# Where the second half's routing stands: from ahead of the first half's experts into their first quads

## The chip, the cores and the metric

The kernel runs on one core of a Trainium2 chip. The metric is the time of one execution on the device in microseconds, as the median of several runs; the profile shows one more execution, taken by the hardware profiler.

## What is computed

A layer norm over channels, a convolution in the frequency domain with a residual, and then a mixture of experts over 8192 tokens of 64 channels. The part that the change touches is the second one: each token picks 2 of 16 experts.

```python
logits = jnp.einsum('bsd,de->bse', x, gate_w) + gate_b
probs = jax.nn.softmax(logits, axis=-1)
top_probs, top_idx = jax.lax.top_k(probs, 2)
top_probs = top_probs / jnp.sum(top_probs, axis=-1, keepdims=True)
dispatch = jnp.sum(jax.nn.one_hot(top_idx, n_experts, dtype=x.dtype) * top_probs[..., None], axis=-2)
h1 = jnp.einsum('bsd,edh->bseh', x, w1)
h2 = jnp.einsum('bsd,edh->bseh', x, w2)
hidden = jax.nn.silu(h1) * h2
expert_out = jnp.einsum('bseh,eho->bseo', hidden, w3)
return jnp.einsum('bseo,bse->bso', expert_out, dispatch)
```

`x` there is the layer norm of each token, and the result is added to the token.

## The kernel before

The kernel is written by hand for each engine, with semaphores; the order on an engine is the order of the code. The tokens are worked in two halves of 32 tiles of 128. For each half:

- Routing: `route(k)` on DVE finds the two largest logits of each token (masks in `chosen`), ACT takes one exponential, and `weights(k)` makes the two weights.
- Places: PE counts each expert's tokens from the masks (`counts_for`), sums ranks (`ranks_for`) and addresses (`places_for`); DVE rounds, picks and adds between them (`sort_places`), and `past_of`, `owners_for` and `owners_of` give the expert of each block of 125 sorted rows.
- Sorting, 16 steps a half, two tiles a step: DVE makes one-hots (`one_hots`, L1257 and L1260), PE multiplies them with the tokens' rows (`sort_pair`, L886) and transposes them for later (`turn_first`, `turn_later`, L894), ACT copies both out (`sorted_out`, `hott_out`), and POOL scatters the sorted rows to device memory with an indirect DMA (L1429).
- Experts: the sorted rows are 97 blocks in 25 quads of 4 blocks; two quads are an octet. SP loads an octet (L448), PE transposes it (`transpose_tokens`, L944), ACT copies it (`tokens_out`), and each quad goes through `up` (L977, L978), `gate` on ACT, `product` on DVE (L1342) and, two quads later, `down` (L990), `y_out` on ACT (L645) and a store by SP (L454). DVE also fetches the experts' weights of a quad two quads ahead into a ring of four (`fetch`, L1332). Quads are numbered 0 to 49 over both halves.
- Return: POOL gathers each token's expert rows (L1435), DVE and ACT weigh and split them, PE adds them to the tokens with the transposed one-hots (L1008), and SP stores the result (L432). Half 0's return runs in half 1's quads, half 1's return stands at the end.

Before, half 1's routing stands among half 0's one-hots (after step 7 of 16), its places behind the last one, and 2 of its 16 sorts ahead of half 0's experts; the other 14 sorts are spread over quads 0 to 18 by `sorts_in`. The buffers `y_parts` lie where the sorted rows were; POOL zeroes them (L1448) when all scatters have landed.

## Time and profile before

| | us |
|---|---|
| median of 3 runs (363.59 to 366.25) | 365.81 |
| the profiled execution | 368.36 |
| its span, first to last instruction | 366.1 |

In the profile PE is busy 275.4 us (75% of the span), DVE 243.9 (67%), ACT 208.6 (57%) and POOL 98.6 (27%); the mean granted clock of TensorE is 0.804 of full speed. Matmuls overlap in the engine, so PE's busy time is no measure of its peak. The convolution part lasts until about 80 us of the span, half 0's sorting begins at about 102, its experts at 156, half 1's experts at 235, and half 1's return fills the time from about 330 on.

### The profile page before, as it was taken

Reading aid. Unit: us, or ns where it says so; the run is one execution under the profiler, and the core shown is the slowest. Engines: PE = TensorE matmul, PEld = TensorE weight load, DVE = VectorE, ACT = ScalarE, POOL = GpSimd, SP = SyncE. Lnnn points to the kernel's source line nnn. Section 1 sums busy time; section 2 is a strip of 40 time slices with the busy share of each in tenths; the row PEclk is TensorE's granted clock in tenths of the full one; section 3 lists DMA queues with packets and bytes.
Section 4 is the critical chain, followed back from the end, with each engine's and each line's share of the span. In section 5 each row is a group of like instructions: output and inputs, shape, how many; then the busy total and the mean of one; then the engine's idle time right before and its main releaser. Section 6 shows DMA issues by size and latency. Waiting matters only on the chain.

```text
span 366.1 us, 8278 instructions
## 1 busy us (share of the span) xinstructions
PE 275.4 (75%) x2819; PEld 232.1 (63%) x2819; DVE 243.9 (67%) x658; ACT 208.6 (57%) x486; POOL 98.6 (27%) x96
## 2 busy tenths in 40 slices
PE   3969675857646457379999997893889789854695
PEld 3928354757234334278988897793878788853484
DVE  1982754579799977959878857332576666615585
ACT  4868844664046474357888784242657556623374
POOL 2008065331026253111222134023123220007550
PEclk9967995555655587569999998566999989995879
DMA  7996333331012020403444543244345442233451
GB/s 216 348 229 253 121 120 121 123 123 44 0 38 90 20 90 36 148 23 103 120 135 109 136 124 89 56 111 126 76 120 136 110 130 75 59 90 92 134 149 57
DMA packets 43343, 40.99 MB, mean 112 GB/s; under 512 B 26804, under 2 KB 38160, under 8 KB 42664
## 3 DMA queue, kind: packets, MB, share of 16 engines
q1 hardware_dynamic: 39976, 29.97, 28.0%
q0 software_dynamic: 3168, 10.50, 9.3%
q8 instruction: 24, 0.39, 0.5%
q14 instruction: 15, 0.12, 0.1%
q10 hardware_dynamic: 160, 0.01, 0.0%
HBM read 20.52 MB, written 19.95 MB: 111 GB/s over the span
## 4 chain that ended last, share of the span: by engine, by line
PE 48%; DVE 25%; ACT 8%; issue 8%; DMA 6%; SPq 2%; another core or an unknown queue 2%; POOL 1%; DVEq 0%; ACTq 0%; POOLq 0%
PE banks L990 12%; PE banks L977 7%; PE banks L978 6%; PE banks L1008 5%; DVE tok L1260 4%; DMA w_raw<-in_L_ffn_w 4%; PE banks L944 4%; DVE xs L1353 3%; PE banks L886 3%; PE banks L775 2%; DVE tok L1257 2%; PE banks L894 2%; PE banks L1000 2%; DVE xs L1346 2%
## 5 line engine op out<-in xcount | busy, mean ns | idle before, releaser
L1342 DVE SCALAR_TENSOR_TENSOR power<-banks,fold 128x500 f32<-128x500 f32 (+1 forms) x50 | 33.1, 662 | 52.3 <-ACT fold L638 34.2
L1429 POOL DMA_INDIRECT sorted_x<-xs,addr x32 | 34.2, 1070 | 100.4 <-ACT xs L602 97.5
L990 PE MATMUL banks<-w_all,power 128*125 x388 | 56.2, 292 | 6.6 <-ACT filt L645 5.6
L1435 POOL DMA_INDIRECT xs<-sorted_y,back x32 | 31.6, 989 | 99.3 <-DMA sorted_y<-filt 50.4
L990 PEld LDWEIGHTS banks<-w_all,power 128*125 128x125 f32 x388 | 50.8, 205 | 8.7 <-issue 7.5
L602 ACT CAST xs<-banks 128x384 f16<-128x384 f32 x64 | 27.6, 450 | 38.9 <-PE banks L886 36.6
L653 ACT CAST xs<-xs 64x320 f16<-64x320 f32 x64 | 29.2, 456 | 32.1 <-DVE xs L1346 16.1
L1332 DVE COPY work<-w_all 128x512 uint16 (+1 forms) x194 | 39.5, 266 | 7.9 <-issue 7.9
L977 PE MATMUL banks<-shared,work 128*128 128x125 f16 x291 | 42.0, 232 | 3.6 <-ACT shared L630 2.3
L978 PE MATMUL banks<-shared,work 128*128 128x125 f16 x291 | 41.9, 230 | 0.0
L886 PE MATMUL banks<-shared,tok 128*64 128x131 f16 x320 | 24.9, 282 | 18.9 <-DVE tok L1260 18.0
L1353 DVE TENSOR_TENSOR xs<-xs 64x320 f16<-64x320 f32 x64 | 31.0, 484 | 5.5 <-ACT xs L653 4.5
L638 ACT ACTIVATE fold<-banks 128x500 f32<-128x500 f32 (+1 forms) x50 | 29.3, 586 | 8.5 <-PE banks L978 7.1
L630 ACT COPY shared<-banks 128x500 f16<-128x500 f16 (+1 forms) x50 | 25.8, 567 | 14.2 <-PE banks L944 13.9
L977 PEld LDWEIGHTS banks<-shared,work 128*128 128x128 f16 x291 | 30.4, 106 | 5.2 <-ACT shared L630 2.7
L886 PEld LDWEIGHTS banks<-shared,tok 128*64 128x64 f16 x320 | 17.4, 166 | 25.8 <-DVE tok L1260 20.6
L1260 DVE SCALAR_TENSOR_TENSOR tok<-perm,local,tok 128x320 f16<-128x320 f16 x64 | 32.1, 541 | 0.0
L978 PEld LDWEIGHTS banks<-shared,work 128*128 128x128 f16 x291 | 30.6, 105 | 0.0
L944 PE MATMUL banks<-ident,w_raw 100*128 100x100 f16 (+1 forms) x250 | 17.2, 221 | 11.6 <-issue 11.3
L944 PEld LDWEIGHTS banks<-ident,w_raw 100*128 100x128 f16 (+1 forms) x250 | 14.0, 107 | 13.8 <-issue 13.0
L1346 DVE TENSOR_TENSOR xs<-xs,w_loc 128x320 f32<-128x320 f32 x32 | 15.6, 489 | 10.2 <-DMA xs<-sorted_y,back 9.7
L894 PE MATMUL banks<-ident,tok 128*128 128x128 f16 x160 | 18.1, 257 | 0.0
(190 smaller groups left out, 564.6 us busy)
## 6 DMA issues: line engine op xcount, KB each, us to landing
sorted_x<-zeros SPq DMA_DIRECT2D x2, 3125.0 KB
w_raw<-sorted_x SPq DMA_DIRECT2D x24, 250.0 KB
sorted_y<-filt SPq DMA_DIRECT2D x24, 125.0 KB
sorted_y<-enh SPq DMA_DIRECT2D x24, 125.0 KB
w_raw<-in_L_ffn_w SPq DMA_DIRECT2D x5, 512.0 KB, 16.4
xs<-in_x SPq DMA_DIRECT2D x8, 256.0 KB, 5.6
out<-cen_sq SPq DMA_DIRECT2D x8, 256.0 KB
shared<-in_t_fwd SPq DMA_DIRECT2D x1, 1024.0 KB, 8.3
```

Source lines behind the costliest of these rows:

```text
L638: nc.scalar.activation(gated[:, q % 2, 0:w], bank[q % 2][:, 0:w], ACT.Silu, scale=1.0 / WSCALE).then_inc(silu_done, 1)
L886: last = nc.tensor.matmul(banks[SORT_PAIR][tile_half(h), a, at:at + ROW], hot[:, :, s], rows[:, 2 * n + h, 0:ROW], start=True, stop=True)
L944: last = nc.tensor.transpose(bank[XT_BANK].bitcast(F16)[:, r * apart:r * apart + w], xg[0:w, n % XG_RING, r * P:(r + 1) * P], ident16[0:w, ...
L977: nc.tensor.matmul(dst, up_weights(k, i, b, a, experts), tokens[:, b, :], start=True, stop=False)
L978: last = nc.tensor.matmul(dst, up_weights(k, i, b, a + 1, experts), tokens[:, b, :], start=False, stop=True)
L990: last = nc.tensor.matmul(y_bank(q)[0:BW, b * C:(b + 1) * C], hid[:, q % RING, b * BW:(b + 1) * BW], of_expert(experts[(q % NQ % 2) * QUAD ...
L1260: nc.vector.scalar_tensor_tensor(hot[h], slot_iota, local[:, k, 0, 2 * j + h:2 * j + h + 1], hot[h], ALU.is_equal, ALU.add).then_inc(hot_d ...
L1332: last = nc.vector.tensor_copy(fetched_w[:, (q % FETCH_RING) * QUAD + b, 0:parts_read * HID], w_all[:, bass.ds(fetching[o][(i % 2) * QUAD ...
L1342: nc.vector.scalar_tensor_tensor(hid[:, q % RING, 0:w], bank[2 + q % 2][:, 0:w], HSCALE / WSCALE, gated[:, q % 2, 0:w], ALU.mult, ALU.mult ...
L1353: nc.vector.tensor_tensor(of_tile[:, :, 1, :], yl[m % YL_RING][tile_half(h), :, :], of_tile[:, :, 0, :], ALU.subtract).then_inc(ylo_done, 1)
L1429: nc.gpsimd.indirect_dma_start(out=sorted_x[k].rearrange("(g s) c -> g (s c)", s=GRP), out_offset=bass.IndirectOffsetOnAxis(ap=addr[:, k, ...
L1435: nc.gpsimd.indirect_dma_start(out=yl[m % YL_RING].rearrange("g s c -> g (s c)"), out_offset=None, in_=sorted_y[k].rearrange("(g s) c -> g ...
```

## The change

Half 1's routing and places are moved behind the start of half 0's experts. On DVE `sort_places` is split into `group_counts`, `local_places` and `addresses`; `route(1)` and the group counts follow the first two fetches, and the rest stands in quads 0 to 3. On PE `counts_for(1)` stands between the first transposes and the first `up`, and ranks, places and owners behind the ups of quads 0, 1 and 3. Half 1's results of these steps go to other PSUM banks (`misc_of`, `LOCAL_BANK` and the like). All 16 sorts of half 1 stand in quads 5 to 20, one in each. The waits for `owner_done` of both halves become one for each half. Half 1's first octet is transposed in quad 23 in place of 24 (`octet_after`). The zeroing of `y_parts` moves from POOL to DVE, behind the fetch of the first quad of half 1. The third result's store by SP goes behind the last y stores. The exponential of half 1 and the table load of ACT move behind the first `tokens_out`.

```diff
-PAST_AFTER, OWNERS_AFTER, ROUTE_AFTER = 4, 8, 7
-COUNTS_AFTER, RANKS_AFTER, PLACES_AFTER = 12, 13, 14
-UPFRONT, SORT_STEPS = 2, 19
+PAST_AFTER, OWNERS_AFTER, MEANS_AFTER = 4, 8, 6
+SORT_START, SORT_STEPS = 5, 16
+LOCAL_BANK, STEP_BANK, ADDR_BANK, OWNER_BANK = (0, 4), (1, 5), (2, 4), (3, 5)
+SIZES_AT = 8
...
-STORE_AFTER = {13: 0, 17: 1, 21: 2}
+STORE_AFTER = {13: 0, 17: 1}
...
-            left = HP - UPFRONT
-            return range(HP + UPFRONT + left * i // SORT_STEPS, HP + UPFRONT + left * (i + 1) // SORT_STEPS) if i < SORT_STEPS else range(0)
+            j = i - SORT_START
+            return range(HP + HP * j // SORT_STEPS, HP + HP * (j + 1) // SORT_STEPS) if 0 <= j < SORT_STEPS else range(0)
+
+        def octet_after(q):
+
+            k, i = q // NQ, q % NQ
+            if i == NQ - 2 and k + 1 < HALVES:
+                return OCTETS * (k + 1)
+            if k < HALVES and i % 2 == 0 and i < NQ - 1:
+                return OCTETS * k + i // 2 + 1
+            return None
+
+        def misc_of(k):
+
+            return bank[MISC_BANK] if k == 0 else bank[Y_BANK][:, BLK // 2:]
...
             tokens_out(0)
+            gap_exponential(1)
+            load_table(ACT.Silu)
...
+                pe.wait_ge(owner_done, k + 1)
+                nc.tensor.load(used, owner[0:1, k, o * OCT:o * OCT + len(used)])
+                return [nc.tensor.snap(r, min_val=0, max_val=E - 1) for r in used]
...
-                if n == COUNTS_AFTER:
-                    counts_for(1)
-                if n == RANKS_AFTER:
-                    ranks_for(1)
-                if n == PLACES_AFTER:
-                    places_for(1)
-                for a in range(2):
-                    sort_pair(n, a)
-                turn_first(n)
-            owners_for(1)
-            pe.wait_ge(mean_parts_done, 1)
-            nc.tensor.transpose(bank[0].bitcast(F16)[:, 0:P], mean_parts[:, :, :].rearrange("p a t -> p (a t)"), ident16[:, :]).then_inc(mean_rows_ps, 1)
-            for n in range(HP, HP + UPFRONT):
...
             pe.wait_ge(mean_rows_done, 2)
-            pe.wait_ge(owner_done, HALVES)
             pe.wait_ge(wsplit, 3)
-            pe.wait_ge(hott_done, HP + UPFRONT)
-            experts = {0: owners(0)}
+            pe.wait_ge(hott_done, HP)
             transpose_tokens(0)
+            counts_for(1)
             for q in range(HALVES * NQ + 1):
                 k, i = q // NQ, q % NQ
                 n = OCTETS * k + i // 2
                 if k < HALVES:
                     up(k, i, experts[n])
+                if q == 0:
+                    ranks_for(1)
+                if q == 1:
+                    places_for(1)
+                if q == 2:
+                    pe.wait_ge(misc_taken, HALVES)
+                if q == 3:
+                    owners_for(1)
...
-                if k < HALVES and i % 2 == 0 and n + 1 < HALVES * OCTETS:
-                    experts[n + 1] = owners(n + 1)
-                    pe.wait_ge(hott_done, HP + UPFRONT + sum(len(sorts_in(j)) for j in range(q)))
-                    transpose_tokens(n + 1)
+                if octet_after(q) is not None:
+                    later = octet_after(q)
+                    experts[later] = owners(later)
+                    pe.wait_ge(hott_done, HP + sum(len(sorts_in(j)) for j in range(q)))
+                    transpose_tokens(later)
...
-            def sort_places(k):
+            def group_counts(k):
 
                 dve.wait_ge(counts_ps, k + 1)
-                rounded_up(groups[:, k, :], groups_f[:, k, :], bank[MISC_BANK][:, 0:CHUNKS], (GRP - 1) / 2.0, 1.0 / GRP, 1.0).then_inc(groups_done, 1)
+                rounded_up(groups[:, k, :], groups_f[:, k, :], misc_of(k)[:, 0:CHUNKS], (GRP - 1) / 2.0, 1.0 / GRP, 1.0).then_inc(groups_done, 1)
+
+            def local_places(k):
+
                 dve.wait_ge(sizes_ps, k + 1)
-                rounded_up(nblk[:, k:k + 1], nblk_f[:, k:k + 1], bank[2][0:E, 0:1], (GBLK - 1) / 2.0, 4.0 / GBLK, 4.0).then_inc(nblk_done, 1)
+                rounded_up(nblk[:, k:k + 1], nblk_f[:, k:k + 1], misc_of(k)[0:E, SIZES_AT:SIZES_AT + 1], (GBLK - 1) / 2.0, 4.0 / GBLK, 4.0).then_inc(nblk_done, 1)
                 if k == 0:
                     mean_of_tokens()
                 dve.wait_ge(local_ps, k + 1)
-                step(of_choice(local[:, k, :, :], bank[0], k))
+                step(of_choice(local[:, k, :, :], bank[LOCAL_BANK[k]], k))
+
+            def addresses(k):
+
                 dve.wait_ge(addr_ps, k + 1)
-                step(nc.vector.tensor_scalar(stepped, bank[1][:, :], lane_slot[:, :], None, ALU.is_le))
-                step(nc.vector.tensor_tensor(stepped_to, stepped, bank[2][:, :], ALU.mult))
+                nc.vector.tensor_copy(spare_base[:, :], misc_of(k)[:, HT:2 * HT])
+                nc.vector.tensor_copy(block_end[:, k:k + 1], misc_of(k)[0:E, 5:6]).then_inc(misc_taken, 1)
+                dve.wait_ge(misc_taken, k + 1)
+                step(nc.vector.tensor_scalar(stepped, bank[STEP_BANK[k]], lane_slot[:, :], None, ALU.is_le))
+                step(nc.vector.tensor_tensor(stepped_to, stepped, bank[ADDR_BANK[k]], ALU.mult))
...
             dve.wait_ge(in_perm, 16)
             route(0)
             weights(0)
-            sort_places(0)
+            group_counts(0)
+            local_places(0)
+            addresses(0)
             for n in range(HP):
                 if n == 1:
                     logits_out(1)
                 if n == 2:
                     experts_of_groups(0)
+                if n == 3:
+                    parts_of_mean()
                 if n == PAST_AFTER:
                     past_of(0)
                 if n == OWNERS_AFTER:
                     owners_of(0)
-                if n == ROUTE_AFTER:
-                    route(1)
-                one_hots(n)
-            sort_places(1)
-            past_of(1)
-            experts_of_groups(1)
-            parts_of_mean()
-            weights(1)
-            rows_of_mean()
-            owners_of(1)
-            for n in range(UPFRONT):
-                one_hots(HP + n)
-            for n in sorts_in(0):
+                    rows_of_mean()
                 one_hots(n)
             dve.wait_ge(wsplit, 3)
-            dve.wait_ge(owner_done, HALVES)
...
             for i in range(FETCH_AHEAD):
                 fetch(i)
+            route(1)
+            group_counts(1)
             for k in range(HALVES):
                 for i in range(NQ):
                     q = NQ * k + i
...
                     if q + FETCH_AHEAD < HALVES * NQ:
                         fetch(q + FETCH_AHEAD)
                     if k == 0:
+                        if i == 0:
+                            local_places(1)
+                        if i == 1:
+                            addresses(1)
                         if i == 2:
+                            past_of(1)
+                            experts_of_groups(1)
+                            weights(1)
+                        if i == 3:
+                            owners_of(1)
                             slot_weights(0)
-                        if i == SORT_STEPS + 1:
+                        if i == SORT_START + SORT_STEPS + 1:
                             slot_weights(1)
                     else:
                         if i == 0:
                             dve.wait_ge(wloc_done, HALVES)
+                            for r in range(SORT_RING):
+                                dve.wait_ge(scattered[r], 16 * len(range(r, HALVES * HP, SORT_RING)))
+                            for r in range(SPLIT_RING):
+                                last = nc.vector.memset(y_parts[r].rearrange("g s a h c -> g (s a h c)"), 0.0)
+                            last.then_inc(parts_zero, 1)
...
-            for r in range(SORT_RING):
-                pool.wait_ge(scattered[r], 16 * len(range(r, HALVES * HP, SORT_RING)))
-            for r in range(SPLIT_RING):
-                last = nc.gpsimd.memset(y_parts[r].rearrange("g s a h c -> g (s a h c)"), 0.0)
-            last.then_inc(parts_zero, 1)
```

On DVE, at the end of half 0's sorting, the order before goes from the last one-hots (L1257, L1260) at once to half 1's places; the places are `groups_f` to `back_f`.

```order
L1257 TENSOR_SCALAR tok<-perm,local 128x320 x2
L1260 SCALAR_TENSOR_TENSOR tok<-perm,local,tok 128x320 x2
L1201 TENSOR_SCALAR groups_f<-banks1 128x4
L1202 TENSOR_SCALAR groups<-groups_f 128x4
L1201 TENSOR_SCALAR nblk_f<-banks1 16x1
L1202 TENSOR_SCALAR nblk<-nblk_f 16x1
L1206 TENSOR_TENSOR shared<-banks0,chosen 128x1024
L1208 TENSOR_REDUCE local<-shared 128x64
L1241 TENSOR_SCALAR shared<-banks0,tables 128x512
L1242 TENSOR_TENSOR shared<-shared,banks1 128x512
L1243 TENSOR_REDUCE addr_f<-shared 128x32
L1244 SCALAR_TENSOR_TENSOR back_f<-addr_f,tables,banks1 128x32
```

After, eight fetches of weights stand behind the last one-hots, then `route(1)`, of which these rows are the second part, the group counts, and product 0 (L1363).

```order
L1204 SCALAR_TENSOR_TENSOR work<-chosen,work 128x512
L1190 TENSOR_REDUCE m2<-work 128x32
L1206 TENSOR_TENSOR gap<-m2,m1 128x32
L1193 TENSOR_TENSOR cand<-work,m2 128x512
L1194 TENSOR_TENSOR cand<-cand,rev_iota 128x512
L1190 TENSOR_REDUCE top<-cand 128x32
L1196 TENSOR_TENSOR chosen<-cand,top 128x512
L1220 TENSOR_SCALAR groups_f<-banks3 128x4
L1221 TENSOR_SCALAR groups<-groups_f 128x4
L1363 SCALAR_TENSOR_TENSOR power<-banks1,fold1 128x500
L1348 TENSOR_LOAD owner
```

Half 1's route has moved here from among the one-hots, and everything of its places from `nblk_f` on has gone behind product 0.

On PE, in half 0's sorting (`sort_pair` L886, `turn_first` L894), the order before has counts and ranks of half 1 between steps 12, 13 and 14 of the sorting.

```order
L886 MATMUL banks2<-shared,tok 64x131 x10
L894 MATMUL banks3<-ident16,tok 128x128 x5
L838 MATMUL banks1<-ones,chosen 128x1 x8
L842 MATMUL banks0<-chosen,perm 128x512 x2
L886 MATMUL banks2<-shared,tok 64x131 x10
L894 MATMUL banks3<-ident16,tok 128x128 x5
L849 MATMUL banks1<-groups,perm 16x1 x4
L852 MATMUL banks0<-perm,groups 128x512 x4
L855 MATMUL banks0<-perm,groups 128x512 x4
```

After, the sorting (now L903 and L911) runs through, and the counts (L851, L855) stand between the first transposes of tokens (L964) and the first up matmuls (L988, L989).

```order
L911 MATMUL banks3<-ident16,tok 128x128 x5
L903 MATMUL banks2<-shared,tok 64x131 x10
L911 MATMUL banks3<-ident16,tok 128x128 x5
L964 MATMUL banks3<-ident16,w_raw 128x100 x10
L851 MATMUL banks3<-ones,chosen 128x1 x8
L855 MATMUL banks2<-chosen,perm 128x512 x2
L988 MATMUL banks0<-shared,work 128x125
L989 MATMUL banks0<-shared,work 128x125
```

The ranks (L863, L866, L869) follow the last up matmul of quad 0, ahead of the second octet's transposes.

```order
L988 MATMUL banks1<-shared,work 128x125
L989 MATMUL banks1<-shared,work 128x125
L863 MATMUL banks3<-groups,perm 16x1 x4
L866 MATMUL banks2<-perm,groups 128x512 x4
L869 MATMUL banks2<-perm,groups 128x512 x4
L940 TENSOR_LOAD owner
L941 ISA
L964 MATMUL banks3<-ident16,w_raw 128x100 x10
L988 MATMUL banks0<-shared,work 128x125
```

So on PE the first up waits for the counts, and these for the route on DVE.

## Rows read from the trace of the kernel before

**Rows 1.** The page: the chain's shares by engine.
```profile
PE 48%; DVE 25%; ACT 8%; issue 8%; DMA 6%; SPq 2%; another core or an unknown queue 2%; POOL 1%; DVEq 0%; ACTq 0%; POOLq 0%
```

**Rows 2.** Stretches (us): busy PE, PEld, DVE, ACT, POOL; clock, DMA share, GB/s.
```profile
101.61:113.71 12.10, 8.25 (x87) 5.84 (x88) 12.00 (x35) 7.61 (x26) 4.55 (x5) 0.50 0.16 56
113.71:122.17 8.46, 2.09 (x22) 1.47 (x20) 8.08 (x14) 2.82 (x11) 3.24 (x3) 0.50 0.16 58
122.17:135.23 13.06, 7.83 (x100) 5.84 (x100) 12.39 (x39) 8.75 (x31) 6.65 (x6) 0.76 0.18 65
135.23:149.92 14.69, 9.22 (x67) 4.70 (x67) 10.76 (x31) 6.06 (x19) 3.79 (x4) 0.73 0.16 52
...
174.54:224.93 50.39, 47.29 (x645) 43.16 (x644) 39.45 (x123) 39.79 (x105) 14.34 (x15) 1.00 0.43 119
224.93:236.58 11.65, 9.83 (x79) 9.19 (x77) 4.40 (x18) 3.94 (x10) 0.00 (x0) 0.56 0.32 84
236.58:260.86 24.28, 17.75 (x176) 17.29 (x176) 7.99 (x31) 9.46 (x21) 5.74 (x6) 0.72 0.39 102
```

**Rows 3.** DVE in order of time, end of the sorting: start, us, instruction, [idle before].
```profile
127.73 0.49 DVE L1257 TENSOR_SCALAR tok<-perm,local 128x320 f16<-128x320 f16 x2
...
133.87 0.52 DVE L1257 TENSOR_SCALAR tok<-perm,local 128x320 f16<-128x320 f16 x2 [0.67 <-remote]
...
149.51 0.19 DVE L1226 TENSOR_TENSOR both_parts<-ident 128x64 f16<-128x64 f16 x1
...
153.11 1.82 DVE L1332 COPY work<-w_all 128x512 uint16 x8 [0.43 <-issue]
...
160.40 0.68 DVE L1342 SCALAR_TENSOR_TENSOR power<-banks,fold 128x500 f32<-128x500 f32 x1 [4.12 <-PE banks L978]
```

**Rows 4.** PE in order of time: half 1's ranks, then half 0's first tokens.
```profile
135.82 1.89 PE L852 MATMUL banks<-perm,groups 128*128 128x512 f16 x4
...
156.27 1.01 PE L944 MATMUL banks<-ident,w_raw 100*128 100x100 f16 x10 [2.02 <-issue]
158.42 0.29 PE L977 MATMUL banks<-shared,work 128*128 128x125 f16 x1 [1.14 <-ACT shared L630]
```

**Rows 5.** POOL in order of time: scatters (L1429), first of six gathers (L1435).
```profile
126.91 2.16 POOL L1429 DMA_INDIRECT sorted_x<-xs,addr  x1 [0.54 <-issue]
...
130.72 1.05 POOL L1429 DMA_INDIRECT sorted_x<-xs,addr  x1 [0.30 <-issue]
...
145.22 0.96 POOL L1429 DMA_INDIRECT sorted_x<-xs,addr  x1 [0.44 <-ACT xs L602]
...
243.80 0.99 POOL L1435 DMA_INDIRECT xs<-sorted_y,back  x1 [20.30 <-DMA sorted_y<-filt]
```

**Rows 6.** SP's loads of sorted tokens, and the DMA in 140 to 160 by half microseconds.
```profile
147.92 1.62 SPq L448 DMA_DIRECT2D w_raw<-sorted_x  x4
...
GB/s 0 0 0 0 0 328 0 0 0 0 154 174 0 236 92 0 0 23 67 159 251 241 243 223 248 230 236 161 0 0 246 82 0 328 0 0 0 0 0 16
```

**Rows 7.** A DVE fetch beside POOL's memset, that memset, and DVE's own of `zeros`.
```profile
220.68 3.16 DVE L1332 COPY work<-w_all 128x512 uint16 x4 [0.60 <-issue]
...
219.84 3.66 POOL L1448 MEMSET xs<- 128x1280 f16 x3 [1.67 <-issue]
...
L1060 DVE MEMSET zeros<- 128x256 uint32 x1 | 0.3, 272 | 0.0
```

**Rows 8.** PE's sort groups in 174.5 to 217.5, which holds 11 sorts.
```profile
L886 PE MATMUL banks<-shared,tok 128*64 128x131 f16 x104 | 8.5, 259 | 0.0
L894 PE MATMUL banks<-ident,tok 128*128 128x128 f16 x55 | 5.1, 223 | 0.0
```

**Rows 9.** DVE at the hole in half 1's first quads.
```profile
249.64 0.68 DVE L1342 SCALAR_TENSOR_TENSOR power<-banks,fold 128x500 f32<-128x500 f32 x1 [5.14 <-remote]
```

**Rows 10.** SP's last store of a result (L432), and the chain's wait for the last y.
```profile
322.50 0.65 SPq L432 DMA_DIRECT2D out<-cen_sq  x1
...
325.32 4.26 DMA sorted_y<-filt
```

More of the change, by code:

```diff
@@ L611, in _ @@
             act.wait_ge(wsplit, 3)
-            for n in range(HP + UPFRONT):
+            for n in range(HP):
                 for a in range(2):
@@ L823, in window @@
                 return perm[:, at:at + count * HT]
-            misc = bank[MISC_BANK]
             def counted(k):
@@ L841, in counts_for @@
                 for j in range(2):
-                    nc.tensor.matmul(bank[0], below, chosen[:, k, j, :, :].rearrange("p e t -> p (e t)"), start=(j == 0), stop=False)
+                    nc.tensor.matmul(local_bank, below, chosen[:, k, j, :, :].rearrange("p e t -> p (e t)"), start=(j == 0), stop=False)
             def ranks_for(k):
+                local_bank, step_bank = bank[LOCAL_BANK[k]], bank[STEP_BANK[k]]
                 pe.wait_ge(groups_done, k + 1)
@@ L848, in ranks_for @@
                     at = SIZE_AT + EC * (CHUNKS - 1 - c)
[L849 removed]
+                    last = nc.tensor.matmul(misc_of(k)[0:E, SIZES_AT:SIZES_AT + 1], perm[:, at:at + E], groups[:, k, c:c + 1], start=(c == 0), stop=(c == CHUNKS - 1))
                 last.then_inc(sizes_ps, 1)
                 for c in range(CHUNKS):
[L852 removed]
+                    last = nc.tensor.matmul(local_bank, counted(k)[c], window(LOCAL_AT, c, 0, E), start=False, stop=(c == CHUNKS - 1))
@@ L853, in ranks_for @@
                 last.then_inc(local_ps, 1)
                 for c in range(CHUNKS):
-                    nc.tensor.matmul(bank[1], counted(k)[c], window(LOCAL_AT, c, 1, E), start=(c == 0), stop=(c == CHUNKS - 1))
+                    nc.tensor.matmul(step_bank, counted(k)[c], window(LOCAL_AT, c, 1, E), start=(c == 0), stop=(c == CHUNKS - 1))
             def places_for(k):
+                misc, addr_bank = misc_of(k), bank[ADDR_BANK[k]]
                 pe.wait_ge(nblk_done, k + 1)
+                if k:
+                    pe.wait_ge(local_taken, k + 1)
@@ L865, in places_for @@
-                nc.tensor.matmul(bank[2][:, (E - 1) * HT:E * HT], ones[0:E, :], spare_of, start=False, stop=False)
-                nc.tensor.matmul(bank[2], sized, steps_of[:, 1:].unsqueeze(2).to_broadcast([E, E, HT]), start=False, stop=True).then_inc(addr_ps, 1)
+                    nc.tensor.matmul(addr_bank, counted(k)[c], window(GLOBAL_AT, c, 1, E), start=(c == 0), stop=False)
+                nc.tensor.matmul(addr_bank[:, (E - 1) * HT:E * HT], ones[0:E, :], spare_of, start=False, stop=False)
@@ L915, in _, with owners @@
             places_for(0)
+            regs = [[nc.tensor.alloc_register(f"owner{s}_{b}") for b in range(OCT)] for s in range(3)]
+            def owners(n):
+                k, o = n // OCTETS, n % OCTETS
+                used = regs[n % 3][0:blocks_of(o)]
+                pe.wait_ge(owner_done, k + 1)
+                nc.tensor.load(used, owner[0:1, k, o * OCT:o * OCT + len(used)])
+                return [nc.tensor.snap(r, min_val=0, max_val=E - 1) for r in used]
+            experts = {}
             for n in range(HP):
```

48 lines of the change are left out of this document (23 added, 25 removed).

## The prediction

> **What bounds the kernel now.** I read the page first, then the stretches around the two places at which the second half meets the first. The page says that no single engine sets the whole span: the chain that ended last is PE for 48% and DVE for 25% [rows 1]. The windows say which engine rules where [rows 2]. From 101.61 to 149.92 us it is DVE: it is busy 12.00 of 12.10, 8.08 of 8.46, 12.39 of 13.06 and 10.76 of 14.69 us, while PE has 8.25, 2.09, 7.83 and 9.22. In that time DVE makes the one-hots of half 0 (101.61 to 113.71 and 122.17 to 135.23), routes half 1 between them (113.71 to 122.17), and works out half 1's places behind them (135.23 to 149.92). From product 5 (174.54) to product 21 (224.93) it is PE: 47.29 of 50.39 at full clock. Half 0's experts start only when all of the DVE work and two sorts of half 1 are through: the transposes of the first tokens at 156.27, the first up matmul at 158.42, product 0 at 160.40 [rows 3, 4]. Yet half 0's last scatter is issued at 145.22 and would be ready earlier still, had DVE not been at half 1's routing [rows 5].
>
> All sums are made in the profiled execution, 368.36 us, 2.3 us of it outside its span of 366.1; the median of the runs is 365.81, and I carry the difference over to it unchanged.
>
> **Term A, an earlier start.** Without the routing between them the one-hots take 12.10 + 13.06 us less the 0.67 of a wait on something remote [rows 2, 3] = 24.5; the four small steps for the means that move in and the new copy of spare_base take about 0.2 each, as the 0.19 of such a small row [rows 3], 0.8 together. They end at 101.6 + 25.3 = 126.9. Two fetches (1.82 and 0.43 of loading registers [rows 3], 2.1) bring 129.0, route(1) of 8.46 brings 137.5. The counts of half 1 now stand on PE ahead of the first up matmul: eight one-column and two 512-column matmuls, some 1.3 at half clock, since a 512-column matmul steps at 0.42 to 0.45 there (four in 1.89 [rows 4]). The first up matmul thus comes at 138.8 instead of 158.42: **19.6 earlier**. The tokens must be there by then. One-hot set 10 was complete at 127.73 and its scatter was issued at 130.72, 3.0 later; so the last scatter goes at 129.9. From the last scatter (145.22) to the load's issue (147.92) it was 2.7 [rows 3, 5, 6]; the four loads fill the DMA from about 148.5 to 154 [rows 6], so the first takes until 150.5 or so. That is 5.3 in all: tokens in SBUF at 135.2, transposed and copied (1.01 and 1.05 until 158.42 in rows 4) by 137.4. The route, not the transfer, decides, by 1.4 us. So the wait does not cover the whole route: 137.5 lies behind it. ACT's exponential and its table load of half 1 fit beside that.
>
> **Term B, quads 0 to 4 pay for the places.** Product 0 comes 2.0 after the first up, at 140.8. From there to product 5 DVE has five products at 0.6 to 0.7 [rows 3], five fetches at 0.9 to 1.2, the rest of the routing (10.76 busy in 135.23 to 149.92, less 1.0 for the means and group counts counted above: 9.8), half 0's slot weights (1.2, five small rows of 0.2 to 0.3), and two one-hot sets of 1.35 (nine of them, with a few small rows, in 13.06 less 0.67) for quads 5 and 6: 3.0 + 5.3 + 9.8 + 1.2 + 2.7 = 22.0. In the old place DVE stood idle 3.9 us for PE; some of that is filled with fetches now, but PE does ranks (3.7 at half clock [rows 4]) and places between its up matmuls, and it waits in line for DVE's misc_taken and past_done, with down(0) and up(4) queued behind: I add 2. Product 5 is at 164.8, against 174.54: **9.7 earlier**, 9.9 given back. At half clock PE's own work in these quads is about as long as DVE's, so the clock matters little there.
>
> **Term C, a sort in every quad from 5 to 20.** Products 5 to 21 took 50.39, with 11 sorts, and with one fetch of 3.16 in place of 0.9 (two took 1.82 in rows 3) beside POOL's memset [rows 7]: 48.1 without it. Now there are 16 sorts in these 16 quads. A sort is ten matmuls and five transposes on PE, (8.5 + 5.1) / 11 = 1.2 us busy [rows 8], with overlap 1.0 to 1.2. Five more make 53.1 to 54.1; I take 53.5. DVE stays below that at 1.35 for a one-hot set, 0.6 for a product and 0.9 for a fetch, and ACT had 39.79 of the 50.39 [rows 2]; PE's 3.3 a quad decides. Product 21 is at 218.3, against 224.93: **6.6 earlier**. A plain quad is (48.1 - 11 x 1.1) / 16 = 2.25.
>
> **Term D, quads 21 to 24.** Before, 11.65 us with the clock at 0.56 on the average [rows 2], since the hole of the memset and the late transposes of half 1's first octet let PE run dry. The octet is now transposed a quad earlier and DVE is not held, so four plain quads, 9.0: product 25 at 227.3, **9.3 earlier**. The load of that octet needs the last scatter; with the last sort in quad 20 that lands some two quads ahead of quad 23.
>
> **Term E, quads 25 to 30.** Before, 24.28 us at a mean clock of 0.72, with one hole of 5.14 us in which DVE waited for something remote, while POOL issued its first six gathers from 243.80 on [rows 2, 5, 9]. Six plain quads are 13.5. The memset comes to DVE here: no row shows it on DVE; 256 words took 0.27 [rows 7], so three of 640 words are 2.0, of which I count 1. That bounds the stretch by 14.5 below. Above, by the old 24.3. The same six gathers come again, a few quads into half 1, so I keep the hole of about 5.5 but not the half clock: 20. Product 31 is at 247.3, against 260.86: **13.6 earlier**.
>
> **Term F, the end.** From product 31 on nothing changes, but the store of 256 KB that SP issued at 322.50, two y stores ahead of the last [rows 10], now goes behind them. At some 330 GB/s that is 0.8 of the DMA; the last y store ended the chain with 4.26 [rows 10]. I count 0.5 (0 to 0.8). In all 14.1 us: 354.3 in a profiled execution, **351.7** for the median.
>
> **A rule that speaks against it.** In half 0's sorting, 16 scatters now follow 16 one-hot sets without a break. In the trace scatters beside one-hots take about 1.05, with one of 2.16 [rows 5]; I take the 1.05 that most of them have, and rival 3 takes the 2.16. The Trainium skill (SBUF — State Buffer, section "SBUF: two separate sides") states that a VectorE instruction in a two-port mode keeps GpSimd from the shared port, so that it cannot write descriptors, and gives 620 ns growing to about 3100 ns. By it the scatters would be several times slower; the rows agree with it in kind at one scatter only.
>
> **The rivals.** (1) The turn is free: no hole at the gathers, E is 14.5, and the time is 346. For it: PE is saturated when it gets there, and holds its clock. Against: the hole came with the gathers. Chance 0.2. (2) The turn is as bad as before, or a sorting quad costs 3.5: E 24.3 or C 56, 355.5 to 360. For it: bank 7 is shared by turned hots and tokens in every octet. Chance 0.2. (3) The change does not do what it says: each scatter takes 2.16 + 0.3 as in rows 5, so the sixteenth, counted from 105.5, ends at 144.9, tokens are turned at 152.4, the first up comes only 6 earlier, and DVE's places still follow it: 13.6 of the gain is gone, 365. Chance 0.05. (4) Slower: PE's granted clock stays at 1.2 GHz through the sorting quads. In 224.93 to 236.58 PE was busy 9.83 of 11.65 and still had 0.56 [rows 2], so a filled PE need not get its clock back; quads 0 to 4, where PE waits for DVE, would drop it. A sorting quad then doubles, by 3.3. Four such quads take the gain, five and a half make it slower by over 1%, ten would give 385. Against: in the old start the clock rose within a few quads (full clock from 174.54 on). Chance 0.1 in all, a third of it with the gain only just gone.
>
> **How the numbers follow.** My forecast (348 to 355.5) has 0.45, the rivals 0.2, 0.2, 0.05 and 0.1. The range runs from the free turn, 344.5 (346 less 1.5 for the bounds of A and F), to rival 2's end with the 1.5 of B, 361.5; outside are rivals 3 and 4 and some 0.05 at the fast end. A difference of 1% (3.7 us) is about what can be told from no change here. Faster by more needs 362 or less: 0.45 + 0.2 + 0.19, so 0.84. Within 1%: rival 3 and the mild third of rival 4, 0.09. Slower: 0.07.
>
> **What would show it.** In the profile after: one-hots of half 0 without a break, ending near 127; route(1) from 129 to 137.5; first up near 139; product 5 near 165; full clock from quad 6 on; quads 5 to 20 at 3.3; no fetch of 3 us; product 25 near 227. I am wrong if the first up comes after 145, if product 5 is less than 6 earlier than 174.54, or if the sorting quads take over 3.7.

## The result, and the profile after

The changed kernel takes 355.4 us in the median of 10 runs (352.84 to 358.92) against 365.83 of 10 runs before: ratio 0.971, 95% interval 0.967 to 0.975. A ratio here is of the runs within 1.5% of their kernel's fastest and a median is of all runs, so the two can differ by up to 0.8%. The forecast was 351.7, with a range of 344.5 to 361.5. The profiled execution takes 357.82 us, its span is 355.9, its mean clock 0.842. Where the 10.2 us of span were won and lost (start of product k on DVE, us):

| product | before | after | earlier by | forecast |
|---|---|---|---|---|
| 0 | 160.40 | 144.74 | 15.7 | 19.6 |
| 5 | 174.54 | 166.33 | 8.2 | 9.7 |
| 21 | 224.93 | 217.59 | 7.3 | 6.6 |
| 25 | 236.58 | 226.89 | 9.7 | 9.3 |
| 31 | 260.86 | 250.56 | 10.3 | 13.6 |
| 49 | 323.26 | 314.39 | 8.9 | |
| end | 366.1 | 355.9 | 10.2 | 14.1 |

So more than a quarter of the forecast gain is missing, in two places: at the start, and in quads 25 to 30. Of the chain's shares on the page only DVE's moves by more than three points, 25% to 19% [rows 1].

```profile
PE 50%; DVE 19%; DMA 9%; ACT 9%; issue 8%; another core or an unknown queue 3%; POOL 1%; DVEq 1%; ACTq 0%; SPq 0%; POOLq 0%
```

The windows answer to [rows 2]: products 0 to 5, 5 to 21, 21 to 25, 25 to 31 (columns as there).

```profile
144.74:166.33 21.59, 15.74 (x185) 12.47 (x185) 20.57 (x63) 8.47 (x20) 0.00 (x0) 0.98 0.12 31
166.33:217.59 51.26, 50.38 (x679) 44.91 (x677) 42.55 (x138) 43.85 (x123) 16.07 (x16) 1.00 0.44 126
217.59:226.89 9.30, 7.61 (x97) 6.93 (x96) 5.67 (x23) 5.24 (x12) 0.64 (x1) 1.00 0.44 119
226.89:250.56 23.67, 16.30 (x176) 15.24 (x176) 9.53 (x34) 9.32 (x21) 5.75 (x6) 0.86 0.40 108
```

First DVE rules (20.57 of 21.59), then PE (50.38 of 51.26). In the last stretch no engine is busy for three quarters of it, and the clock is down again. The start, in order of time on DVE, PE, ACT, POOL and SP, answers to [rows 3 to 6]:

```profile
123.41 0.52 DVE L1287 TENSOR_SCALAR tok<-perm,local 128x320 f16<-128x320 f16 x2 [1.11 <-PE banks L911]
130.11 1.82 DVE L1353 COPY work<-w_all 128x512 uint16 x8 [0.56 <-issue]
139.96 0.42 DVE L1196 TENSOR_TENSOR chosen<-cand,top 128x512 f16<-128x512 bf16 x1
...
132.40 0.80 PE L903 MATMUL banks<-shared,tok 128*64 128x131 f16 x10 [2.09 <-ACT wcol L617]
140.50 0.99 PE L964 MATMUL banks<-ident,w_raw 100*128 100x100 f16 x10 [6.65 <-DMA w_raw<-sorted_x]
...
131.70 0.48 ACT L616 CAST xs<-banks 128x384 f16<-128x384 f32 x1 [0.86 <-remote]
...
114.31 2.10 POOL L1466 DMA_INDIRECT sorted_x<-xs,addr  x1 [0.60 <-ACT xs L616]
...
130.22 1.01 POOL L1466 DMA_INDIRECT sorted_x<-xs,addr  x1 [0.30 <-issue]
134.20 0.96 POOL L1466 DMA_INDIRECT sorted_x<-xs,addr  x1 [0.44 <-issue]
...
136.90 1.62 SPq L462 DMA_DIRECT2D w_raw<-sorted_x  x4
```

The route ends at 140.38 and PE's transposes begin at 140.50, released by the DMA: the two arrive together, and the transfer is the later one. The last scatter goes at 134.20, not at 129.9. Ahead of it DVE loses 1.11 at 123.41 behind PE, and PE's last sort waits 2.09 for ACT, which waits for something remote while scatters go back to back.

Sorting quads, the early octet and the moved zeroing (groups of PE's two sort operations in products 5 to 21, PE's transposes of half 1's first octet, then DVE) answer to [rows 7, 8]; a sort is (12.2 + 7.3) / 16 = 1.2 busy, as before:

```profile
L903 PE MATMUL banks<-shared,tok 128*64 128x131 f16 x150 | 12.2, 259 | 0.0
L911 PE MATMUL banks<-ident,tok 128*128 128x128 f16 x80 | 7.3, 222 | 0.0
...
223.65 0.60 PE L964 MATMUL banks<-ident,w_raw 100*128 100x100 f16 x10 [1.22 <-DMA w_raw<-sorted_x]
...
229.00 1.94 DVE L1413 MEMSET xs<- 128x640 uint32 x3 [0.24 <-issue]
```

PE has to wait for that octet's load: 1.22 us here, 0.9 to 2.2 in the other eight profiles with all sorts in quads 5 to 20 and the octet in quad 23. The last scatter was issued only at 217.27.

The hole of [rows 9] is still there: the first and last of six gathers on POOL, then DVE, ACT and PE.

```profile
233.40 0.99 POOL L1472 DMA_INDIRECT xs<-sorted_y,back  x1 [15.18 <-DMA sorted_y<-filt]
...
239.73 0.95 POOL L1472 DMA_INDIRECT xs<-sorted_y,back  x1 [0.30 <-issue]
...
237.80 0.68 DVE L1363 SCALAR_TENSOR_TENSOR power<-banks,fold 128x500 f32<-128x500 f32 x1 [4.52 <-PE banks L989]
242.96 0.68 DVE L1363 SCALAR_TENSOR_TENSOR power<-banks,fold 128x500 f32<-128x500 f32 x1 [3.94 <-ACT fold L649]
...
242.06 0.38 ACT L656 ACTIVATE filt<-banks 125x256 f32<-125x256 f32 x1 [6.71 <-remote]
...
242.74 1.93 PE L1001 MATMUL banks<-w_all,power 128*125 x8 [6.05 <-ACT filt L656]
```

Product 28 waits for PE matmuls whose records ended 3 us before it began. At the end the last y's wait is 3.83 in place of 4.26 [rows 10], and product 49 to the end takes 41.5 in place of 42.8.

### The profile page after: what moved, and what is told of

The parts are those of the page before. It is cut to its first block, busy times and chain, and to the rows that moved or that the text cites. A ratio compares the mean times of both kernels' runs of the same rounds, so it can differ in the third digit from the quotient of the medians.

```text
span 355.9 us, 8280 instructions
## 1 busy us (share of the span) xinstructions
PE 271.4 (76%) x2819; PEld 228.1 (64%) x2819; DVE 243.3 (68%) x663; ACT 208.3 (59%) x486; POOL 96.3 (27%) x93
## 4 chain that ended last, share of the span: by engine, by line
PE 50%; DVE 19%; DMA 9%; ACT 9%; issue 8%; another core or an unknown queue 3%; POOL 1%; DVEq 1%; ACTq 0%; SPq 0%; POOLq 0%
PE banks L1001 10%; PE banks L988 5%; PE banks L989 5%; PE banks L1019 5%; PE banks L964 4%; PE banks L903 4%; PE banks L911 4%; DMA w_raw<-sorted_x 3%; PE banks L750 3%; DMA xs<-sorted_y,back 2%; PE banks L788 2%; PE banks L725 2%; DVE xs L1374 2%; PE banks L1011 2%
## 5 line engine op out<-in xcount | busy, mean ns | idle before, releaser
L1363 DVE SCALAR_TENSOR_TENSOR power<-banks,fold 128x500 f32<-128x500 f32 (+1 forms) x50 | 33.0, 661 | 44.5 <-ACT fold L649 34.7
L1466 POOL DMA_INDIRECT sorted_x<-xs,addr x32 | 35.4, 1107 | 98.5 <-ACT xs L616 95.9
L1001 PE MATMUL banks<-w_all,power 128*125 x388 | 53.5, 282 | 8.3 <-ACT filt L656 6.0
L1001 PEld LDWEIGHTS banks<-w_all,power 128*125 128x125 f32 x388 | 47.8, 194 | 10.9 <-issue 9.6
L1353 DVE COPY work<-w_all 128x512 uint16 (+1 forms) x194 | 37.1, 255 | 7.5 <-issue 7.5
L616 ACT CAST xs<-banks 128x384 f16<-128x384 f32 x64 | 28.0, 455 | 20.7 <-PE banks L903 19.6
L988 PE MATMUL banks<-shared,work 128*128 128x125 f16 x291 | 39.9, 225 | 0.1
L989 PE MATMUL banks<-shared,work 128*128 128x125 f16 x291 | 39.7, 223 | 0.0
L641 ACT COPY shared<-banks 128x500 f16<-128x500 f16 (+1 forms) x50 | 25.9, 567 | 21.7 <-PE banks L964 21.6
L903 PE MATMUL banks<-shared,tok 128*64 128x131 f16 x320 | 25.1, 275 | 15.9 <-DVE tok L1290 11.8
L903 PEld LDWEIGHTS banks<-shared,tok 128*64 128x64 f16 x320 | 17.7, 165 | 21.3 <-DVE tok L1290 15.9
L988 PEld LDWEIGHTS banks<-shared,work 128*128 128x128 f16 x291 | 28.9, 101 | 2.6 <-ACT shared L641 1.2
L964 PE MATMUL banks<-ident,w_raw 100*128 100x100 f16 (+1 forms) x250 | 16.3, 215 | 17.8 <-issue 9.0
L989 PEld LDWEIGHTS banks<-shared,work 128*128 128x128 f16 x291 | 29.5, 101 | 0.0
L964 PEld LDWEIGHTS banks<-ident,w_raw 100*128 100x128 f16 (+1 forms) x250 | 13.0, 102 | 20.8 <-issue 19.2
L656 ACT ACTIVATE filt<-banks 125x256 f32<-125x256 f32 (+1 forms) x26 | 9.8, 375 | 19.1 <-PE banks L1001 12.1
```

Source lines behind the costliest of these rows:

```text
L903: last = nc.tensor.matmul(banks[SORT_PAIR][tile_half(h), a, at:at + ROW], hot[:, :, s], rows[:, 2 * n + h, 0:ROW], start=True, stop=True)
L964: last = nc.tensor.transpose(bank[XT_BANK].bitcast(F16)[:, r * apart:r * apart + w], xg[0:w, n % XG_RING, r * P:(r + 1) * P], ident16[0:w, ...
L988: nc.tensor.matmul(dst, up_weights(k, i, b, a, experts), tokens[:, b, :], start=True, stop=False)
L989: last = nc.tensor.matmul(dst, up_weights(k, i, b, a + 1, experts), tokens[:, b, :], start=False, stop=True)
L1001: last = nc.tensor.matmul(y_bank(q)[0:BW, b * C:(b + 1) * C], hid[:, q % RING, b * BW:(b + 1) * BW], of_expert(experts[(q % NQ % 2) * QUAD ...
L1353: last = nc.vector.tensor_copy(fetched_w[:, (q % FETCH_RING) * QUAD + b, 0:parts_read * HID], w_all[:, bass.ds(fetching[o][(i % 2) * QUAD ...
```

## The experiments

**Theory.** Three things act: the route in the wait (worth an earlier start, less what quads 0 to 4 pay), the octet transposed a quad earlier, and the zeroing off POOL. The hole in quads 27 to 29 is the burst of six gathers: while POOL issues them back to back, PE's completions reach the other engines late. **Rivals.** The turn between the halves makes most of the gain; the hole belongs to the meeting of the halves and not to the gathers. Ratios are to the kernel before, run beside each, with 95% intervals.

**e1_route_back.**
```diff
     for n in range(HP):
+        if n == 7:
+            route(1)
         one_hots(n)
...
-    route(1)
     group_counts(1)
```


> Only the routing of half 1 (8.5 us on DVE) goes back between half 0's one-hot sets 6 and 7; its places, counts and sorts stay where the change put them. Theory (the gain is an earlier start less what quads 0 to 4 give back, plus a better turn into half 1): the one-hots, the last scatter and the landing of the tokens all come 8.5 later than the 140.5 of the changed kernel, and only some 1 to 2 us of that comes back, because DVE has nothing else before the first up matmul; product 0 near 152, product 5 near 173, time about 362, ratio to before near 0.99. Rival (the gain is made at the turn and a shift of the start is absorbed by quads 0 to 20): product 25 within 2 us of the changed kernel's 226.9, time 355 to 358.

Measured 362.32, ratio 0.990 (0.982 to 0.997). POOL's last scatter and PE's first transposes:

```profile
140.46 0.96 POOL L1467 DMA_INDIRECT sorted_x<-xs,addr  x1 [1.57 <-ACT xs L616]
...
146.66 0.99 PE L964 MATMUL banks<-ident,w_raw 100*128 100x100 f16 x10 [7.64 <-DMA w_raw<-sorted_x]
```

Product 0 comes at 150.90, product 5 at 172.50, product 25 at 234.50, 7.6 later than after the change. The route in the wait is worth 6.9 us of the 10.4; the shift is not absorbed.

**e2_pool_memset** (POOL zeroes behind the last scatter, as before).
```diff
-    for r in range(SPLIT_RING):
-        last = nc.vector.memset(y_parts[r]..., 0.0)
+    for r in range(SPLIT_RING):      # on POOL
+        last = nc.gpsimd.memset(y_parts[r]..., 0.0)
```


> Only the three zeroings of y_parts go back from DVE to POOL, behind the last scatter as before the change. Theory: they lie beside a DVE fetch again, which takes about 3.2 us in place of 0.9, and product 25 comes about 2 us later than 226.9; the DVE time saved (1.9) lies in half 1's first quad and returns up to 1; time about 356.5. Rival (the turn makes most of the gain, since the held DVE lets PE run dry and takes the clock with it): quads 21 to 25 take 11.5 or more at a mean clock well below 1 and the time is 360 or more.

Measured 355.97, ratio 0.969 (0.964 to 0.974), not to be told from the change. The zeroing fell beside a fetch of a single block (1.19, some 0.9 more than such a fetch takes elsewhere), and product 25 comes 82.5 after product 0, against 82.15 after the change, not 2 later. With the sorts ending in quad 20, it makes no measured difference which engine zeroes.

**e3_octet_late** (`octet_after` gives half 1's first octet in quad 24).
```diff
-    if i == NQ - 2 and k + 1 < HALVES:
-        return OCTETS * (k + 1)
-    if k < HALVES and i % 2 == 0 and i < NQ - 1:
+    if k < HALVES and i % 2 == 0 and OCTETS * k + i // 2 + 1 < HALVES * OCTETS:
```


> Only the transposes of half 1's first octet of tokens go back from quad 23 to quad 24. Theory: tokens have landed by then either way, so what it costs is one pass PE - ACT - PE with nothing between, about 1.5 us at product 25, 0.5 to 1.5 in the end; time about 356.5. Rival (these transposes are what lets PE run dry at the turn): product 25 is 3 or more later than 226.9, and the clock falls in quads 24 to 26.

Measured 357.96, ratio 0.979 (0.972 to 0.987), 2.6 us above the change in the median. DVE's product 25:

```profile
228.37 0.68 DVE L1361 SCALAR_TENSOR_TENSOR power<-banks,fold 128x500 f32<-128x500 f32 x1 [4.09 <-ACT fold L647]
```

From product 24 to 25 it is 4.92 in place of 1.33, and the clock is at half from 225.9 to 232.8, as the rival said. But the quads just ahead went faster without the octet: products 21 to 25 take 10.95 in place of 9.30, so 1.65 is what the late octet costs there, and the theory's 1.5 had that size right. The rest of the difference is not placed; this profile also lost 1.9 in quads 5 to 10, after its clock had been at half from 154.3 to 164.5. Put back one at a time, route, octet and zeroing cost 6.9, 2.6 and 0.6 in the medians, together about the 10.4 that the change brought.

**e8_before_octet** (the other way round: `octet_after` of the change put into the kernel before, nothing else).
```diff
-    if k < HALVES and i % 2 == 0 and n + 1 < HALVES * OCTETS:
-        transpose_tokens(n + 1)
+    if octet_after(q) is not None:
+        transpose_tokens(octet_after(q))
```


> The kernel before the change, with nothing but the transposes of half 1's first octet in quad 23 in place of 24. Theory (this part is worth its 3 us by itself, as putting it back cost the changed kernel 0.8%): products 21 to 25 take about 9.5 in place of 11.65, ratio 0.990 to 0.994. Rival (before the change the memset on POOL held a DVE fetch for 3.16 right there and PE ran dry anyway): ratio 0.997 or above, products 21 to 25 still over 11.

Measured 364.52 against 368.61, ratio 0.984 (0.978 to 0.991; the medians give 0.989). DVE's fetch beside POOL's zeroing, then products 21 to 25:

```profile
224.99 3.06 DVE L1342 COPY work<-w_all 128x512 uint16 x4 [0.68 <-issue]
...
229.13:235.80 6.67, 6.23 (x78) 5.52 (x76) 4.39 (x18) 3.92 (x10) 0.00 (x0) 1.00 0.41 106
```

The fetch is held as long as before [rows 7], and still products 21 to 25 take 6.67 in place of 11.65: the late transposes alone let PE run dry there. Part of the 11.65 seems to be the clock: e7_before_paced, with the same late transposes, takes 9.64 at a mean clock of 0.84 in place of 0.56. The early octet is worth more here than in the changed kernel (e3_octet_late), where PE has to wait for its load. The hold of the fetch agrees with the Trainium skill (SBUF — State Buffer, section "SBUF: two separate sides"): a VectorE step in a two-port mode and a GpSimd step shut each other out for a whole instruction. Its price lies ahead of product 21: 5.50 from product 20 on, against 3.86 after the change.

**e4_paced_gathers** (the changed kernel; in POOL's loop of gathers).
```diff
+    if 1 <= m < YL_RING:
+        pool.wait_ge(hid_done, NQ + 2 + m)
     gather(m)
```


> Half 0's first six gathers no longer go back to back: gather m (1 to 5) waits on POOL until product 26 + m is made, one per quad, still three quads ahead of its use. Theory (the hole of 6 us on PE in quads 27 to 29, which came with the six gathers before and after the change, is caused by the gathers' coming in a burst): PE has no gap over 2 us there, the clock stays high past 241, products 25 to 31 take about 17 in place of 23.67, time about 350. Rival (the hole comes with the meeting of the halves, their loads, stores or weights, and the gathers only happen to be there): the hole of 5 us or more stays, and the time is 355 within 1.5. Third possibility (each gather costs PE a fixed 1 us wherever it is): no single hole, but products 25 to 31 still take 22 or more and the time stays within 1.5 of 355.

Measured 349.68, ratio 0.955 (0.951 to 0.960). Products 25 to 31, and the pair of gathers that still goes together with the product behind it:

```profile
225.67:244.06 18.39, 15.25 (x189) 13.69 (x190) 9.42 (x35) 9.17 (x21) 4.85 (x5) 1.00 0.51 136
...
233.77 0.96 POOL L1472 DMA_INDIRECT xs<-sorted_y,back  x1 [0.30 <-issue]
...
235.41 0.68 DVE L1363 SCALAR_TENSOR_TENSOR power<-banks,fold 128x500 f32<-128x500 f32 x1 [3.28 <-PE banks L1001]
```

5.3 us are gone and the clock stays at its upper level (2.4 GHz) until 311. Products 31 to 49 take 60.2 against 63.8, and the drops to the lower level at 278.7 and 288.9 don't come either. That these 3.6 are the pacing's is not shown: e1_route_back, with its gathers in a burst, takes 59.8 there, and e12_paced_light 61.7.

**e7_before_paced** (the same two lines in the kernel before).
```diff
+    if 1 <= m < YL_RING:
+        pool.wait_ge(hid_done, NQ + 2 + m)
     gather(m)
```


> The kernel before the change, with nothing but the paced gathers of half 0 (gather m after product 26 + m). Theory (the hole of 5 us in half 1's first quads is the burst's there too, and does not hang on the changed order): products 25 to 31 lose 4 to 6 of their 24.28, ratio to before 0.982 to 0.989, time about 360.5. Rival (before the change the hole came from the half clock and the late turn): ratio above 0.993.

Measured 363.03, ratio 0.987 (0.979 to 0.995). Products 25 to 31 take 18.85 in place of 24.28, as expected. Over all profiles, the seven with six indirect gathers in a row have PE standing still for 4.7 to 6.2 us there, and the six with spaced gathers have no gap above 1.3 between products 25 and 38.

```profile
237.48:256.33 18.85, 16.35 (x190) 15.02 (x190) 7.84 (x31) 9.27 (x21) 4.81 (x5) 0.90 0.46 122
```

**e6_single_gathers** (`NQ + 4 + m` in place of `NQ + 2 + m`).

> The changed kernel; gather m (1 to 5) waits until product 28 + m is made, two quads later than in the paced run, so that no two are back to back (there two pairs still were, and PE's completions came 2 us late behind the first pair). Theory (the hold grows with the gathers in a row, and one alone costs nothing that is seen): products 25 to 31 take 16.5 to 17.5 in place of 18.39, time 348 to 349. Rival (what is left after pacing has other causes): 349.7 within 1, with the same 18.4. If a gather now comes too late for its use, DVE waits for it in quads 30 to 34 and the time is over 351.

Measured 354.37, ratio 0.961 (0.953 to 0.970). Products 25 to 31 take 17.86, but the gathers held back pile up and go in a burst later:

```profile
255.36 0.95 POOL L1472 DMA_INDIRECT xs<-sorted_y,back  x1 [2.33 <-DVE power L1363]
256.62 1.04 POOL L1472 DMA_INDIRECT xs<-sorted_y,back  x1 [0.30 <-issue]
257.96 0.95 POOL L1472 DMA_INDIRECT xs<-sorted_y,back  x1 [0.30 <-issue]
259.21 0.95 POOL L1472 DMA_INDIRECT xs<-sorted_y,back  x1 [0.30 <-issue]
```

There products 34 to 38 take 17.1 in place of 14.4 in the paced run, and the clock falls to half at 262. The burst was moved, the loss moved with it, and the 348 to 349 expected were missed; no weighing on DVE waits for a late gather.

**e5_direct_burst** (six plain transfers in POOL's queue, of fixed rows, so that the first six pairs of tiles hold wrong rows of half 0).
```diff
-    gather(m)
+    if m < YL_RING:
+        pool.dma_start(yl[m]..., sorted_y[0]...[m * P:(m + 1) * P, :]).then_inc(gathered[m], 16)
+    else:
+        gather(m)
```


> The changed kernel; half 0's first six gathers stay back to back on POOL's queue, but as plain transfers of the same size from fixed rows (so the first six pairs of tiles get wrong rows of half 0). Theory (the indirect form holds PE's completions while POOL prepares it): no hole in quads 27 to 29, products 25 to 31 take about 18, time about 350. Rival (any six transfers of 164 KB in a row do it, by their traffic): the hole of 5 us or more stays and the time is 355 within 1.5.

Measured 351.78, ratio 0.958 (0.950 to 0.965). POOL is through with the six in 3.26 us, in place of 7.3:

```profile
231.38 3.26 POOL L1489 DMA_DIRECT2D xs<-sorted_y  x6 [14.79 <-DMA sorted_y<-filt]
...
238.17 0.99 PE L964 MATMUL banks<-ident,w_raw 100*128 100x100 f16 x10 [2.29 <-issue]
...
224.98:244.41 19.43, 16.06 (x170) 14.93 (x171) 9.56 (x35) 9.22 (x20) 3.26 (x6) 0.82 0.47 130
244.41:272.59 28.18, 26.61 (x300) 25.08 (x300) 17.89 (x56) 17.68 (x37) 6.24 (x7) 0.82 0.41 107
```

At products 28 and 29 DVE waits 2.1 at most, but one of 3.46 follows at product 30. Neither side is borne out as it stood. The late signals are gone: between products 25 and 34 none of PE's signals comes over 0.5 us after the recorded end of its matmul, against up to 6.3 in the changed kernel. But PE stands 2.29 ahead of the transposes at 238.17, and the clock is at half from 237.5 to 254.6, so that products 31 to 38 take 28.18 against 25.33 in the changed kernel. From product 25 to 38 it is 47.6, close to the 47.9 to 49.4 of the changed kernel and its variants with the indirect burst, and far from the 43.1 to 43.5 with paced gathers. So the form matters for the signals; whether that is by its length on POOL (0.95 each against 0.54) or by the rows that it fetches is not told apart, and most of the gain in the time is not traced to the gathers.

**e10_changed_again, e11_before_both** (octet and pacing in the kernel before, no routing moved), **e9_paced_warm**, in one set.
```diff
     pe.wait_ge(hott_done, HP)
+    stay_warm(16, bank[1])
     transpose_tokens(0)
```


> The changed kernel itself, to compare with the other two on the same chip: ratio 0.967 to 0.975 as before. In the profile products 0 to 5 take 21.6 and products 25 to 31 about 23.7; product 0 comes between 141.7 and 144.8, as in the runs so far.

> The kernel before the change with two parts alone: half 1's first octet transposed a quad earlier, and the paced gathers; no routing moved. Theory (the parts act at different places and add up): 1.3 to 1.6% for the octet and 1.3% for the pacing, ratio 0.970 to 0.975, as much as the whole change brought. Rival (both mend the same loss, PE running dry in half 1's first quads): no better than the better of the two alone, ratio 0.983 or above.

> The changed kernel with the paced gathers, and 16 idle matmuls of 512 columns on PE in its wait for half 0's first tokens (their result is never read). The question is what PE's clock is worth in quads 0 to 10. Theory (DVE bounds quads 0 to 4 at either clock, PE quads 5 to 10): products 0 to 5 take 21.6 as in every run so far, but products 5 to 10 take about 13.9 as in the runs that had the full clock before product 5, in place of 15.45; the paced kernel's 0.955 falls by 0.3 to 0.5%. Rival (PE catches up by quad 13 whatever its clock): the same ratio within 0.2%. If the idle matmuls outlast the landing of the tokens, product 0 comes later by what is over, at most 1.

Medians: changed 356.23 (ratio 0.977, 0.970 to 0.984), both small edits 356.19 (0.977, 0.969 to 0.986), paced and warmed 353.92 (0.969, 0.959 to 0.978). The kernel before spread widely here (361.47 to 371.1), so the three are compared with each other. Product 0 of the changed kernel (143.48) and its products 0 to 5 (21.57) are as expected, and its products 25 to 31 take 22.7. The two edits of a few lines bring as much as the whole change. In their trace both losses are gone:

```profile
225.23:231.94 6.71, 6.27 (x78) 5.53 (x76) 4.41 (x18) 3.94 (x10) 0.00 (x0) 1.00 0.42 112
231.94:249.30 17.36, 14.67 (x181) 13.20 (x182) 7.87 (x31) 9.36 (x21) 4.86 (x5) 1.00 0.53 141
```

Products 0 to 5 and 5 to 10 of the warmed kernel, then of the changed one in the same set:

```profile
145.37:166.94 21.57, 17.49 (x158) 14.87 (x157) 20.55 (x63) 7.51 (x16) 0.00 (x0) 0.71 0.13 31
166.94:184.04 17.10, 17.10 (x211) 15.32 (x212) 14.18 (x46) 13.08 (x36) 4.79 (x5) 0.86 0.35 103
```
```profile
143.48:165.05 21.57, 17.74 (x160) 14.82 (x158) 20.55 (x62) 7.50 (x16) 0.00 (x0) 0.72 0.12 31
165.05:182.35 17.30, 17.30 (x212) 15.52 (x213) 14.18 (x46) 13.11 (x37) 4.77 (x5) 0.86 0.35 102
```

The warming brought the full clock from 137.5 on, and it was lost at 154.6 all the same, while PE waited for DVE. My theory on it fell: nothing gained in quads 5 to 10. The ratio of 0.969 stands above the 0.955 of pacing alone, taken in another set; in this profile product 0 is the latest of those with the route in the wait (145.37), and PE waits 2.15 for the octet's load. No run pairs warmed and unwarmed in one set.

**e12_paced_light** (paced; two small jobs of DVE out of quads 2 and 3).
```diff
     past_of(1)
-    experts_of_groups(1)
     weights(1)
...
-    slot_weights(0)
+if i == 7:
+    experts_of_groups(1)
+if i == 9:
+    slot_weights(0)
```


> The changed kernel with the paced gathers, and two small jobs of DVE moved out of quads 2 and 3 (the experts of half 1's groups to quad 7, half 0's slot weights to quad 9), 2.5 us of DVE in all. Theory (quads 0 to 4 take 21.6 in every run because DVE is busy 20.6 of them, whatever PE's clock): products 0 to 5 take about 19.1, quads 5 to 20 hide the jobs, product 25 comes 2.5 earlier counted from product 0, and the ratio is near 0.948 against 0.955 for the paced kernel. Rival (PE, at half clock in those quads, is as long): products 0 to 5 take over 20.5 and nothing is left of it by product 15. The clock that quads 0 to 4 lose again and again from about 153 on should show for a shorter time if DVE leaves PE waiting less.

Measured 349.42, ratio 0.957 (0.952 to 0.962), the same as paced alone.

```profile
141.66:162.09 20.43, 17.23 (x155) 13.80 (x155) 18.31 (x54) 6.96 (x14) 0.00 (x0) 0.75 0.13 32
162.09:182.10 20.01, 20.01 (x243) 17.85 (x241) 16.70 (x53) 15.37 (x43) 5.12 (x5) 0.87 0.38 106
```

The rival holds: DVE is 2.2 shorter, 1.2 of it reaches product 5, and then PE is busy without a gap, part of it at half clock. Product 15 comes 55.8 after product 0, against 54.4 in the paced run. Over ten quads PE is the bound when the clock is lost, and DVE is not.

## Why the prediction was right, and where it was not

The direction, the main steps and the range held: the route moved into the wait, quads 0 to 4 paid for the places, the sorts cost PE 1.2 each, the turn got shorter, and 355.4 lies inside. That the total is off by only 3.7 us is in part luck: terms A and E were each short by some 3.8, and B and C together gave 4.6 back. The steps, one by one:

- **Term A was mis-sized**: 15.7 earlier, not 19.6 (product 0 at 141.7 to 145.4 over the other runs with the route in the wait). "The route, not the transfer, decides, by 1.4 us" failed. Fetches and route took 1.8 and 8.5 as forecast, but the last scatter went 4.3 later than 129.9: the stage began 1.2 later, and the two waits on PE and ACT took 3.2. They stand among back-to-back scatters and look like the hole; that they have its cause was not tested. From the issue of the load to the transposes it was 3.6 (136.90 to 140.50), not 2.6. Of the 3.9 that were missed at product 0, 2.9 are the route's own lateness (it ended at 140.38, not 137.5), and about 1.0 are the transposes, which now stood behind the route's end and ahead of the counts.
- **Term B**: quads 0 to 4 took 21.6, not 24; the 2 us that I added for PE waiting in line were not needed. "The clock matters little there" held: 21.57 to 21.60 at clocks from 0.71 to 0.98. What I missed is that a clock lost there is paid in quads 5 to 10: 17.3 in the changed kernel's second profile against 14.1 in the first, both with the order unchanged.
- **Term C**: 51.26, not 53.5; the sort was right and the plain quad too dear, (51.26 - 16 x 1.1) / 16 = 2.1 in place of 2.25. This holds at full clock: in the changed kernel's second profile, with the clock at half from 152.8 to 169.9, the stretch takes 54.48.
- **Term D**: 9.30 against 9.0, but for a reason half wrong. Of the two causes I named for the old 11.65, the late transposes made it alone; the zeroing had its price ahead of product 21, in the 2.3 that term C had already taken off. And the octet's load does not land some two quads ahead: PE waits 1.22 for it in quad 23.
- **Term E failed in one of its parts**: I kept the hole and not the half clock. Both came, 23.67 against 20, with half clock from 241.2 to 248.0. Rival 2's end for E (24.3) was the nearer one.
- **Term F**: the tail gained 1.3, above my 0 to 0.8, but products 31 to 49 lost 1.4 with two clock drops in place of one, so nothing is left of it. That the moved store made the 1.3 is not shown: e8_before_octet has the old place of the store, and its tail takes 41.5 too.

Rival 3 did not happen. It took the Trainium skill's rule on the shared port to its end; half 0's 16 scatters took 1.17 us in the mean against 1.14 before, with 2.10, 1.78 and 1.48 at three, so beside these one-hots the rule's slower transfers show at single scatters only. Rival 4 happened in part and mildly: in seven of the nine profiles with the route in the wait the clock fell to 1.2 GHz at 153 to 156, for 10 to 17 us, which costs up to 3.2 us and doubles no sorting quad for long.

## What to carry to other kernels

A wait is filled up to the later of two chains: price the transfer behind the wait as carefully as the work put into it, its issuing queue included. Ahead of a large rearrangement, look where the engine that rules runs dry with nothing of its own late; here two edits of a few lines at such places gave as much as the rearrangement, and pacing added 1.6% to it. An engine that is made to wait can cost a second time, in the clock of the quads that follow: up to 3.2 us here, in seven of nine profiles.

## What the runs showed of the hardware

A burst of indirect transfers on POOL keeps PE's results from the other engines: the gap on PE comes with every burst of six and goes with pacing, before the change (e7_before_paced) and after it (e4_paced_gathers). After the change the trace's semaphore events have the down product of quad 26, recorded on PE at 234.66, and both up groups of quad 29, recorded until 236.69, signalled at 242.04, 242.13 and 242.22. The 16 up matmuls step by 0.055, so they can't have run in those 0.2 us; this points to signals that were late, not to matmuls, but no run shows where they were held. Behind two gathers in a row DVE's product waited 3.28, behind six 4.52 and then 3.94, and a lone one (241.72 in the paced run) shows no such wait. The Trainium skill (SBUF — State Buffer, section "SBUF: two separate sides") states that TensorE's port waits on nobody and that transfers and compute can't slow each other; if so, what is held is not the port, and the time is lost all the same.
